# Gated linear attention with routed memories: the order of TensorE's products in a step, and their width

### What does this kernel compute?

```python
q = tx @ w_q * scale            # the same w_q for all memories
k = tx @ w_k[m]
v = tx @ w_v[m]
gk = log_sigmoid(tx @ w_gk1[m] @ w_gk2[m] + b_gk[m]) / GATE_NORM
def step(Smat, inp):            # along the tokens, for each of 4 heads
    qt, kt, vt, gt = inp
    Smat = Smat * exp(gt)[..., None] + kt[..., None] * vt[..., None, :]
    return Smat, einsum('...k,...kv->...v', qt, Smat)
```

### What does the change do?

The table SPANS goes: a product now runs over the whole piece of rows that share a memory (512 columns in a shared group, 256 in a routed one), and a product of values over all 256 columns. The scores are made in two halves, around the second tile of the second values. The outputs become two functions: the products inside chunks stand in front of the keys, those across chunks behind them. The last step already had the order inside, then across, and now calls the same functions.

```diff
-            def channels(dst, w, g, span):
+            def channels(dst, w, g):
                 for m, lo, hi in pieces(g):
-                    for at in range(lo, hi, min(span, hi - lo)):
-                        to = min(at + span, hi)
-                        for k in range(2):
-                            ins = mm(dst[:, at:to], w(m)[:, k, :], columns(g, k, at, to), k == 0, k == 1)
+                    for k in range(2):
+                        ins = mm(dst[:, lo:hi], w(m)[:, k, :], columns(g, k, lo, hi), k == 0, k == 1)
                 return ins
...
-            def scores(g):
-                pe.wait_ge(d_qd, g + 1)
...
+            def scores(g, part):
+                if part == 0:
+                    pe.wait_ge(d_qd, g + 1)
...
-                for j, h, c, lo in product(range(TB), range(NH), range(2), range(2)):
+                for j, h, c, lo in product((2 * part, 2 * part + 1), range(NH), range(2), range(2)):
...
-                ins.then_inc(d_s, 1)
+                if part:
+                    ins.then_inc(d_s, 1)
...
+            def inside(g):
                 pe.wait_ge(d_am, g + 1)
                 for j in range(TB):
                     for i in range(2):
...
+            def across(g):
                 pe.wait_ge(d_t, g + 1)
-                for n in range(1, NCH):
+                heads = [lo // CH for _, lo, _ in pieces(g)]
+                for n in range(NCH):
                     j, c = divmod(n, 2)
+                    if n in heads:
+                        continue
...
                 if s >= 1:
-                    outputs(s - 1)
-                if s < NG:
-                    keys(s)
-                    queries(s)
+                    inside(s - 1)
+                keys(s)
+                if s >= 1:
+                    across(s - 1)
+                queries(s)
...
-                    values(s, 1)
+                    values(s, 1, (0,))
+                    scores(s, 0)
+                    values(s, 1, (1,))
                     if s == 1:
                         counts()
                     if routed(s + 2):
                         rows_t(s + 2, 0)
-                    scores(s)
+                    scores(s, 1)
```

More of the change, by code:

```diff
@@ L51 @@
 GRID = 2.0 ** -16
-SPANS = (256, 512, 256, 256, 128), (256, 256, 256, 128, 256), (128, 128, 512, 128, 128), (256, 256, 128, 128, 128), \
[5 rows of a table removed]
 STEP = [4.0 ** (UPPER - 1 - n) for n in range(UPPER)] + [4.0 ** (UPPER - 1 - n) for n in range(UPPER, ROUNDS)]
@@ L1819, in gate @@
                     pe.wait_ge(r_read, 1)
-                channels(bank[4], lambda m: wz[:, m, :, :], g, SPANS[g - 1][1] if g else S).then_inc(d_z, 1)
+                channels(bank[4], lambda m: wz[:, m, :, :], g).then_inc(d_z, 1)
             def keys(g):
@@ L1824, in keys @@
                     pe.wait_ge(d_t, g)
-                channels(bank[5], lambda m: wk[:, m, :, :], g, SPANS[g][2]).then_inc(d_k, 1)
+                channels(bank[5], lambda m: wk[:, m, :, :], g).then_inc(d_k, 1)
             def queries(g):
@@ L1829, in queries, with values @@
                     pe.wait_ge(d_t, g)
-                channels(bank[6], lambda m: wq[:, :, :], g, SPANS[g][3]).then_inc(d_q, 1)
-            def values(g, h):
-                if g or h:
+                channels(bank[6], lambda m: wq[:, :, :], g).then_inc(d_q, 1)
+            def values(g, h, tiles=(0, 1)):
+                if (g or h) and tiles[0] == 0:
                     pe.wait_ge(d_vs, 2 * g + h)
-                for j in (2 * h, 2 * h + 1):
+                for j in [2 * h + at for at in tiles]:
                     m = [p[0] for p in pieces(g) if p[1] <= P * j < p[2]][0]
[L1837 to L1842, removed]
+                    for k in range(2):
+                        ins = mm(bank[7][:, D * (j % 2):D * (j % 2) + D], columns(g, k, P * j, P * j + P),
+                                 wv[:, m, k, :], k == 0, k == 1)
+                if tiles[-1] == 1:
+                    ins.then_inc(d_v, 1)
             def rows_t(g, k):
@@ L1860, in keys_t @@
                 ins.then_inc(d_kp, 1)
-            def scores(g):
-                pe.wait_ge(d_qd, g + 1)
[L1864 to L1874, removed]
-                for j, h, c, lo in product(range(TB), range(NH), range(2), range(2)):
+            def scores(g, part):
+                if part == 0:
+                    pe.wait_ge(d_qd, g + 1)
+                    if g >= 1:
+                        pe.wait_ge(d_ob, g)
+                    turn, out_, route, logit = (step_of(g, f) for f in (12, 13, 15, 16))
+                    if turn is not None:
+                        pe.wait_ge(f_ont, 2 * turn + 2)
+                    if out_ is not None:
+                        pe.wait_ge(f_x1, 2 * out_ + 2)
+                    if route is not None:
+                        pe.wait_ge(f_xt2, 2 * route + 2)
+                    if logit is not None:
+                        pe.wait_ge(f_l8, logit + 1)
+                for j, h, c, lo in product((2 * part, 2 * part + 1), range(NH), range(2), range(2)):
                     lo = lo * CH // 2
@@ L2074, in _ @@
             turned(LAST - 1, (4, 7))
-            outputs_last()
+            inside(NG - 1)
+            across(NG - 1)
             project(LAST - 1, 5)
```

### What does the profiler show before the change?

How to read it: one execution, slowest core, us unless ns; L and a number is a source line. 1 busy time by engine, 2 the same in 40 slices (tenths; PEclk the granted TensorE clock), 3 DMA queues, 4 the chain that set the end, 5 groups by cost and what they waited for, 6 DMA issues and landing times.

```text
span 770.9 us, 25365 instructions
## 1 busy us (share of the span) xinstructions
PE 689.8 (89%) x10943; PEld 611.4 (79%) x10943; DVE 502.1 (65%) x1153; ACT 348.4 (45%) x765; POOL 246.5 (32%) x358
## 2 busy tenths in 40 slices
PE   2989999899999999999999998317899999999993
PEld 2877888688878989899998887316679998999992
DVE  6525875445456678776767777686268778878820
ACT  1645454354545546665556555520253354335410
POOL 4240025445555413223140440001444353113333
PEclk9999999899999999999999999655999999999997
DMA  7960014334345625454534452900643365322213
GB/s 239 390 226 1 31 57 153 111 123 143 124 144 167 193 93 158 136 169 138 169 117 132 140 172 78 303 5 18 216 126 134 60 159 143 107 31 28 29 19 37
DMA packets 75450, 96.79 MB, mean 126 GB/s; under 512 B 11321, under 2 KB 67041, under 8 KB 74186
## 3 DMA queue, kind: packets, MB, share of 16 engines
q1 hardware_dynamic: 62506, 69.78, 27.6%
q0 software_dynamic: 12288, 25.12, 13.3%
q10 hardware_dynamic: 544, 0.27, 0.1%
HBM read 53.78 MB, written 41.55 MB: 124 GB/s over the span
## 4 chain that ended last, share of the span: by engine, by line
PE 79%; DVE 9%; issue 4%; ACT 3%; DMA 3%; POOL 1%; POOLq 0%; DVEq 0%
PE bank L1800 41%; PE attn L1800 27%; PE bank L1758 4%; PE bank L1852 2%; DVE arena L1478 2%; PE bank L1859 1%; DMA big<-o_m,gidx 1%; PE attn L2149 1%; DMA arena<-x_p,idxs 1%; PE attn L1747 1%; PE attn L1962 1%; DMA arena<-in_L_attn_x_dram 1%; POOL big L466 1%; DVE st L1036 1%; DVE big L1047 0%
## 5 line engine op out<-in xcount | busy, mean ns | idle before, releaser
L1800 PE MATMUL attn<-arena 32*32 32x32 f32 (+4 forms) x6048 | 140.8, 226 | 8.6 <-issue 7.3
L1800 PE MATMUL bank<-xT,arena 128*128 128x128 f32 (+2 forms) x900 | 144.3, 315 | 0.7 <-ACT lg L703 0.7
L1800 PEld LDWEIGHTS attn<-arena 32*32 32x32 f32 (+3 forms) x6048 | 114.2, 120 | 33.5 <-issue 17.8
L1800 PEld LDWEIGHTS bank<-xT,arena 128*128 128x128 f32 x900 | 123.9, 192 | 12.3 <-issue 4.4
L466 POOL DMA_INDIRECT big<-o_m,gidx x64 | 71.2, 1112 | 159.5 <-PE bank L1800 119.5
L1800 PE MATMUL bank<-arena,xT 128*128 128x128 f32 (+2 forms) x608 | 105.3, 324 | 0.0
L459 POOL DMA_INDIRECT x_c<-big,sidx x64 | 68.4, 1068 | 114.1 <-PE bank L1800 85.0
L1800 PEld LDWEIGHTS bank<-arena,xT 128*128 128x128 f32 x608 | 86.0, 194 | 9.4 <-issue 3.2
L541 POOL DMA_INDIRECT out_dram<-arena,idxs x32 | 50.8, 1587 | 109.4 <-ACT arena L1006 99.0
L1155 DVE COPY_PREDICATED arena<-causal,attn 128x1024 f32<-128x1024 int32 x24 | 31.6, 1315 | 72.5 <-PE attn L1800 72.5
L523 POOL DMA_INDIRECT arena<-x_p,idxs x32 | 32.7, 1021 | 106.4 <-DVE idxs L1559 71.8
(11 more groups left out here) (301 smaller groups left out, 1238.1 us busy)
## 6 DMA issues: line engine op xcount, KB each, us to landing
x_c<-zeros SPq DMA_DIRECT2D x8, 1024.0 KB, 12.5
xT<-x_c SPq DMA_DIRECT2D x16, 512.0 KB, 3.9
o_m<-arena SPq DMA_DIRECT2D x16, 512.0 KB, 3.6
xT<-in_L_ffn_W_dram SPq DMA_DIRECT2D x8, 1024.0 KB, 8.3
gs<-in_L_ffn_W_dram SPq DMA_DIRECT2D x8, 1024.0 KB, 7.7
arena<-in_L_attn_x_dram SPq DMA_DIRECT2D x8, 512.0 KB, 7.9
xT<-in_L_attn_x_dram SPq DMA_DIRECT2D x8, 512.0 KB, 4.9
out_dram<-xT SPq DMA_DIRECT2D x8, 512.0 KB, 5.5
```

The source lines that it names most:

```text
L1800: return nc.tensor.matmul(out_, l, r, start=a, stop=z, skip_group_check=True)
```

### What were the times without the change?

| what | value |
|---|---|
| time, median of 3 runs | 774.66 us (772.16 to 777.78) |
| the profiled execution's own time | 772.63 us |
| its span | 770.9 us |
| TensorE (PE) busy | 689.8 us, 89% of the span |
| VectorE (DVE) busy | 502.1 us, 65% |
| ScalarE (ACT) busy | 348.4 us, 45% |
| GpSimd (POOL) busy | 246.5 us, 32% |
| PE's share of the chain that ended last | 79% |

### Did it help?

Change in run time: +2.5%.

The changed kernel takes 795.1 us (median of 10 runs, 789.59 to 797.37), the kernel before 773.85 us on the same chips (770.84 to 780.15): 1.0254 times as long, interval 1.0217 to 1.0291. It is slower by about 21 us; the profiled execution has a span of 792.3 us against 770.9.

What follows compares the result with a forecast made beforehand. The prediction took TensorE to bound the kernel in the attention stage's 24 steps. Its terms, -5 + 7 - 3 = -1 us, gave 774 us, range 766 to 783 us, with chance 0.68 of staying within 1%.

Steps and rivals of the forecast that it cites:

- What bounds the kernel: Attention stage, 24 steps: TensorE bounds; busy all 95.00 us from 255 to 350 us, idle only early, 8.45 us.
- Wider products save about 4 to 5 us: TensorE's full passes: 128-column passes merge into about 512 of 256 or more, 8 ns saved a pair; about 5 us.
- Two more exits from small tiles a step, 0.15 us each, 7 us in all: Scores and outputs, each in two parts: 2 x 0.15 x 23, about 7 us more.
- Keys that start earlier close 3 us of idle time: Start of the attention stage: keys no longer wait for products across chunks, closing about 3 of 8.45 us idle.
- The way to the other side: First half of scores, 1.3 us earlier, waits for decayed queries: 0.5 us in 24 steps, about 12 us; 786 us.
- The sum: Whole kernel: -5 (wider products) + 7 (exits from small tiles) - 3 (early idle time) = -1 us.

### Why was the prediction wrong?

It said 774 us and no change; the kernel takes 795.1 us. The main cause is that TensorE now goes from full 128x128 tiles into small ones and back 108 times instead of 62, and that each such excursion costs 0.33 to 0.35 us, over twice the 0.15 us that the forecast gave it.

**What bounds the kernel.** Right in the main: TensorE was busy for all of 255 to 350 us, and what its stream gains or loses is most of the time. That it idles only at the start, from 65 to 160 us, was not right: from 160 to 255 us it was busy for 91.24 of 95.00 us.

**Wider products save about 4 to 5 us.** The term was right: from the first product of the attention stage to the sixth projection of outputs, the time that full passes need at their steady pace, streaming the same columns, fell from 267.5 to 263.3 us. What was missing is that removing instructions moves the code: TensorE's code comes in blocks of 256 instructions, and where a new block begins inside a fast group of small tiles, TensorE can pause for 0.4 to 3.3 us. With the wide products alone, in the order of before, the kernel became 1.5% slower: in the same stretch, pauses inside groups of small tiles took 18.1 us instead of 10.6.

**Two more exits from small tiles a step, 0.15 us each, 7 us in all.** This is the step that failed, by size: the number, 46 more, was right and the price was not. The price came from four transposes that take 0.59 us behind the scores and 0.44 us elsewhere, and that shows one of three parts only. Measured interval by interval, an excursion costs 0.09 us on the last full pass ahead of it, 0.15 us from the last small pass to the first full one, and 0.10 us for the first full pass (its successor's weights begin to load 0.11 us after it starts, where between full tiles they begin with it): 0.33 to 0.35 us. With 46 more of them, the excursions went from 20.6 to 37.6 us, 15.3 us more after the 1.7 us that the small passes themselves gave back, where about 7 was forecast. This is the main cause of the measured 21 us. The Trainium skill (TensorEngine Tiling (Array Packing), Key Properties) says that a change of tiling mode, not just of the tile, drains TensorE; the trace agrees, with 0.15 us on the way out where small passes follow each other every 12.6 ns on average. The same 0.147 us stands between two small shapes: in the kernel before it stands 23 times where tiles of 32 rows (across chunks) were followed by tiles of 64 (inside chunks). Put to the test, one needless small product between two full tiles made a group of values 0.41 us longer, and with the two parts of the outputs side by side again, one excursion a step less, the excursions took 8.4 us less and the changed kernel fell from 1.0254 to 1.0106 times the time of the kernel before.

**Keys that start earlier close 3 us of idle time.** The size came out roughly as said (8.45 to 6.39 us), but by luck. Of the early idle time before, 6.9 us were five pauses inside groups of small tiles, four of them where a block of the code ends, and not waits for keys; in the changed kernel, whose code lies elsewhere, such pauses took 4.6 us there. Over the whole stretch pauses and waits fell from 15.4 to 13.5 us.

**The way to the other side.** Named was a wait of the first half of the scores for the decayed queries. Hardly any such wait shows: in the stage, loads of weights stood for the decayed queries twice, 0.7 us in all. Another one came: the products across chunks now finish one group later, ScalarE's three copies of the outputs end behind the queries, and the transposes or the projection that reuse the banks wait for them. That holds the last passes of the queries by 0.2 us in 21 steps, 4.7 us against 1.0 before.

**The sum.** In the stage up to the sixth projection: -4.2 (streaming) + 17.0 (excursions) - 1.7 (small passes) - 1.9 (pauses and waits) + 6.7 (other full passes that ran slow; of these 3.7 are the wait for the copies, most of the rest half clock) = 15.9 us. Outside it lie 5.5 us more, 4.4 of them from there to the first count of the routing, where a pause of 2 us stands in the last outputs and the granted clock is 0.84 on average against 0.90.

**What stays open.** The wide products alone cost 1.5% and the new order alone 1.1%, which adds up to the whole, but by different means. The widths lost to pauses. The order paid 15.8 us more for excursions, but the pauses inside small groups fell from 10.6 to 0.8 us, so that its stretch was only 3.8 us longer and the rest of its loss came behind. In the changed kernel the pauses happen to take about as long as before, which is why there the excursions show in the time. Only some of the block ends inside small groups show a pause (8 of 44 in the kernel before from 70 to 500 us), those where the block's packet came late; what sets the time at which a packet starts was not found out. Whether the changed kernel gains from moving its code was not tried.

### What carries over to other kernels?

Count the changes of tile size on TensorE as an operation with a price, here 0.33 to 0.35 us for the way there and back, and read that price from the starts of passes on both sides, not from the one group behind; splitting a group of small products to hide a latency has to hide more than that. Before a small difference is put down to an edit, look at whether the code merely moved: here 88 needless instructions at the start, where TensorE waits anyway, cost 43 us. When a producer is moved later, look for who reuses its banks, and how much work is left between.

### What did the runs show of the hardware that was not expected?

TensorE pauses where a block of 256 of its instructions ends inside a fast group of small tiles: in every trace pauses of 0.4 to 3.3 us stand at instruction 194 or 195 of 256, and from 70 to 500 us each of the 94 ends 1.20 to 1.65 us after a packet of 16,384 bytes on the instruction queue. With nothing but the place of the code changed, by 88 needless instructions at its start, such waits went from 8.2 to 32.9 us and the kernel from 771.8 to 815.0 us. Between two full passes a gap of over 0.6 us stands at that place at most twice in a trace, and neither in the kernel before nor in the changed one.

A pause of 1.6 us can cost another microsecond behind it, by the clock. In the changed kernel, with the length, busy times, granted clock and DMA of a window around one pause, and then the chain there:

```profile
262.00:272.00 10.00, 8.44 (x199) 6.43 (x198) 3.53 (x8) 3.18 (x8) 2.90 (x3) 0.83 0.66 202
```

```profile
266.76 1.56 issue
268.32 5.57 PE bank L1794 x20
```

The granted clock is 0.83 on average in that window, a mix of the two levels, and the piece behind the pause takes 5.57 us where other steps need 4.33 us for all of the updates, values and gate, of which it holds the last part of the updates and all the rest.
